# A layer of attention and gated feed-forward: all operations in another order, stack loads issued singly by ScalarE, sums gathered ahead of the values

## The diff under test

The twelve stack loads per round (six for q, six for k) leave SyncE's program. ScalarE issues them, each at a step of its own in a new table. In each of the two gathers per round, the two DMAs of the sums are issued ahead of the four of the values' rows, on a semaphore of their own; the reciprocal waits for the sums alone and the normalization, later, for the values. Nearly every step number is another. The number of operations, their shapes and their buffers stay.

```diff
-GATHER = 16 * 6
+GATHER = 16 * 4
+SUMS = 16 * 2
@@ tables (all others are renumbered in the same way)
-    "load_x": 463, ... "QA": 749, "QA+": 750, "QB": 760, "QB+": 762, "KA": 959, "KA+": 969, "KB": 983, "KB+": 985,
+    "load_x": 497, ... "QA": 649, "QA+": 683, "QB": 714, "QB+": 729, "KA": 946, "KA+": 947, "KB": 949, "KB+": 950,
-    ... "load_q": 869, ... "load_k": 1437,
-    "recip": 3098, "spread": 3209, "spread_read": 3431, "normalize": 3193, ... "store": 3707,
+    "recip": 2922, "spread": 3259, "spread_read": 3445, "normalize": 3198, ... "store": 3662,
+LOAD_AT = [[821, 1009, 1019, 1059, 1061, 1085], [1237, 1251, 1340, 1341, 1369, 1376]]
@@ SyncE
-            def load_terms(stack, part, terms, loaded):
-                for term in terms:
-                    for ab in range(2):
-                        sp.dma_start(rows_of(stack, 2 * term + ab, 0, SLOTS), parts[:, part, ab, :].bitcast(F32)).then_inc(loaded, 16)
-                        if (n := batch_at(AT[name], b, s)) is not None:
-                            own = stack[parity_at(AT[name], par)]
-                            sp.wait_ge(exp_full, past(EXPS * NG * (n - 1)))
-                            sp.wait_ge(qk_hi, 2 * n + i + 1)
-                            load_terms(own, 0, hi_terms, loaded)
-                            sp.wait_ge(qk_lo, 2 * n + i + 1)
-                            load_terms(own, 1, lo_terms, loaded)
+                            for r in range(2):
+                                first, at = 64 * r + 32 * q, 64 * r + 16
+                                sp.dma_start(sums[first:first + 32, :], av_sb[at:at + 33:32, :, :]).then_inc(summed, 16)
                             for j in range(GH):
                                 first, at = 64 * (j // 2) + 32 * q + 16 * (j % 2), 32 * j
                                 sp.dma_start(num[first:first + 16, :, :], av_sb[at:at + 16, :, :]).then_inc(gathered, 16)
-                            for r in range(2):
-                                first, at = 64 * r + 32 * q, 64 * r + 16
-                                sp.dma_start(sums[first:first + 32, :], av_sb[at:at + 33:32, :, :]).then_inc(gathered, 16)
@@ ScalarE
                             act.wait_ge(gathered, past(GATHER * (2 * n + g // 2)))
+                            act.wait_ge(summed, past(SUMS * (2 * n + g // 2)))
+                    for i, (stack, terms, loaded) in enumerate(((q_stack, (0, 2, 1), q_loaded), (k_stack, (0, 1, 2), k_loaded))):
+                        for j, t in enumerate(LOAD_AT[i]):
+                            if (n := batch_at(t, b, s)) is not None:
+                                if j == 0:
+                                    act.wait_ge(exp_full, past(EXPS * NG * (n - 1)))
+                                    act.wait_ge(qk_hi, 2 * n + i + 1)
+                                if j == 4:
+                                    act.wait_ge(qk_lo, 2 * n + i + 1)
+                                nc.scalar.dma_start(rows_of(stack[parity_at(t, par)], 2 * terms[j // 2] + j % 2, 0, SLOTS),
+                                                    parts[:, j // 4, j % 2, :].bitcast(F32)).then_inc(loaded, 16)
@@ VectorE
-                        dve.wait_ge(gathered, 2 * GATHER * (n + 1))
+                        dve.wait_ge(summed, 2 * SUMS * (n + 1))
@@ GpSimd
                     if (n := batch_at(AT["normalize"], b, s)) is not None:
+                        pool.wait_ge(gathered, 2 * GATHER * (n + 1))
                         pool.wait_ge(r_read, 16 * (n + 1))
```

More of the change, by code:

```diff
@@ L42 @@
 AT = {
[3 rows of a table removed]
-    "rope_QA": 679, "rope_QB": 812, "rope_KA": 953, "rope_KB": 1033, "rope_add_q": 1032, "split_q": 832,
-    "split_q_lo": 1043, "load_q": 869, "rope_add_k": 1135, "split_k": 1134, "split_k_lo": 1138, "load_k": 1437,
[4 rows of a table removed]
-    "gather0": 2648, "gather1": 3046, "recip": 3098, "spread": 3209, "spread_read": 3431, "normalize": 3193,
-    "attn_hi": 3301, "attn_lo": 3228, "O0": 3386, "O0+": 3430, "O1": 3432, "O1+": 3433, "read_O0": 3398,
-    "read_O1": 3480, "store": 3707,
[3 rows of a table added]
+    "rope_QA": 710, "rope_QB": 712, "rope_KA": 842, "rope_KB": 859, "rope_add_q": 789, "split_q": 807,
+    "split_q_lo": 861, "rope_add_k": 915, "split_k": 1089, "split_k_lo": 1215, "V0": 818, "V0+": 899, "V1": 845,
[4 rows of a table added]
+    "recip": 2922, "spread": 3259, "spread_read": 3445, "normalize": 3198, "attn_hi": 3298, "attn_lo": 3200, "O0": 3274,
+    "O0+": 3277, "O1": 3284, "O1+": 3304, "read_O0": 3327, "read_O1": 3492, "store": 3662,
 }
 MAX_AT = [
[4 rows of a table removed]
[4 rows of a table added]
 ]
 TURN_AT = [
[4 rows of a table removed]
-]
[L69 to L72, removed]
[4 rows of a table added]
+]
+M_AT = [[1768], [2024], [2202], [2420]]
+HIGH_AT = [[1785], [2086], [2341], [2643]]
+LOW_AT = [[1737], [1977], [2234], [2628]]
+SEND_AT = [[1932, 2007], [2402, 2487], [2493, 2547], [2734, 2898]]
+LOAD_AT = [[821, 1009, 1019, 1059, 1061, 1085], [1237, 1251, 1340, 1341, 1369, 1376]]
 EXP_PE_AT = [
[4 rows of a table removed]
[4 rows of a table added]
 ]
 EXP_AT = [
[4 rows of a table removed]
-]
[L85 to L88, removed]
[4 rows of a table added]
+]
+MASK_AT = [[1938, 1972, 2089, 2175], [2231, 2270, 2362, 2375], [2384, 2561, 2594, 2612], [2627, 2733, 2850, 2851]]
+AV_AT = [[2075, 2076, 2141, 2146], [2269, 2338, 2373, 2404], [2465, 2650, 2671, 2687], [2818, 2840, 2912, 2940]]
+COPY_AT = [[2368], [2624], [2788], [3060]]
+GROUP_TABLES = (MAX_AT, TURN_AT, M_AT, HIGH_AT, LOW_AT, SEND_AT, LOAD_AT, EXP_PE_AT, EXP_AT, MASK_AT, AV_AT, COPY_AT)
 STEPS = sorted({t % SPAN for t in list(AT.values()) + [t for table in GROUP_TABLES for row in table for t in row]})
@@ L238, in layer_kernel @@
         q_loaded, k_loaded = sem("q_loaded"), sem("k_loaded")
-        gathered, recip_done, r_written, r_read = sem("gathered"), sem("recip_done"), sem("r_written"), sem("r_read")
+        gathered, summed, recip_done, r_written, r_read = sem("gathered"), sem("summed"), sem("recip_done"), sem("r_written"), sem("r_read")
         attn_ready, attn_hi, attn_lo = sem("attn_ready"), sem("attn_hi"), sem("attn_lo")
@@ L266, in exp_view, with rows_of @@
             return bank.rearrange("p (h t) -> p h t", h=2)
+        def rows_of(stack, r, slot, slots):
+            return stack[r:P:8, slot:slot + slots, :].rearrange("r h t -> r (h t)").bitcast(F32)
         block = ctx.enter_context(nc.Block())
@@ L276, in _ @@
                 sp.dma_start(raw_of(n), w.rearrange("p c d -> p (c d)")).then_inc(w_in, 16)
-            def rows_of(stack, r, slot, slots):
-                return stack[r:P:8, slot:slot + slots, :].rearrange("r h t -> r (h t)").bitcast(F32)
             def lane_rows(stack, r, slot, slots):
                 return stack[r:P:LANE, slot:slot + slots, :].rearrange("r h t -> r (h t)").bitcast(F32)
-            def load_terms(stack, part, terms, loaded):
-                for term in terms:
-                    for ab in range(2):
-                        sp.dma_start(rows_of(stack, 2 * term + ab, 0, SLOTS), parts[:, part, ab, :].bitcast(F32)).then_inc(loaded, 16)
             def prepare():
@@ L308, in batch @@
                             prepare()
-                    for i, (name, stack, hi_terms, lo_terms, loaded) in enumerate((("load_q", q_stack, (0, 2), (1,), q_loaded),
-                                                                                   ("load_k", k_stack, (0, 1), (2,), k_loaded))):
-                        if (n := batch_at(AT[name], b, s)) is not None:
-                            own = stack[parity_at(AT[name], par)]
-                            sp.wait_ge(exp_full, past(EXPS * NG * (n - 1)))
-                            sp.wait_ge(qk_hi, 2 * n + i + 1)
-                            load_terms(own, 0, hi_terms, loaded)
-                            sp.wait_ge(qk_lo, 2 * n + i + 1)
-                            load_terms(own, 1, lo_terms, loaded)
                     for g in range(NG):
```

## The program it belongs to

```python
x = L0_attn_x                       # (32, 512, 256), float32
xn = layernorm(x)
Q, K, V = xn @ Wq.T + bq, xn @ Wk.T + bk, xn @ Wv.T + bv   # 16 heads of 16
Q, K = rope(Q), rope(K)
scores = where(causal, Q @ K.T / sqrt(16), -1e9)
attn = softmax(scores) @ V          # per batch and head, 512 x 512 scores
a = concat(attn) @ Wo.T + bo
prev = shift_by_one_token(xn)
r = sigmoid((mu_r * xn + (1 - mu_r) * prev) @ W_r.T)
k = (mu_k * xn + (1 - mu_k) * prev) @ W_k.T
out = x + a + r * (square(relu(k)) @ W_v.T)
```

## The kernel as it stood

| | before |
|---|---|
| time, median of 3 | 1991.18 us (1985.02 to 1993.66) |
| profiled execution's own time | 1987.21 us |
| its span | 1985.2 us |
| PE busy | 1894.3 us (95%), 13956 matmuls |
| DVE busy | 1398.1 us (70%) |
| ACT busy | 1160.1 us (58%) |
| POOL busy | 1081.0 us (54%) |
| PE's idle time ahead of the exponentials' score matmuls, in all | 22.9 us, of it 13.0 us until ScalarE's p_second |

### One profiled run, no edit

How to read it: one execution, slowest core, us unless ns; L and a number is a source line. 1 busy time by engine, 2 the same in 40 slices (tenths; PEclk the granted TensorE clock), 3 DMA queues, 4 the chain that set the end, 5 groups by cost and what they waited for, 6 DMA issues and landing times.

```text
span 1985.2 us, 40485 instructions
## 1 busy us (share of the span) xinstructions
PE 1894.3 (95%) x13956; PEld 1279.1 (64%) x13956; DVE 1398.1 (70%) x5046; ACT 1160.1 (58%) x2346; POOL 1081.0 (54%) x974
## 2 busy tenths in 40 slices
PE   3899999999999999999999999999999999999984
PEld 2566666666666666666666666666666666666652
DVE  3577777777767777777776777777777777776760
ACT  2365656566656666666656556656665666665652
POOL 2355656455566455565555565555556645556641
PEclk9899999999999999999999999999999999999987
DMA  6343545443444434454434354444344443445411
GB/s 137 87 97 76 119 105 110 97 100 87 106 108 108 111 87 103 89 121 105 110 88 100 83 120 105 110 95 100 87 110 107 108 111 87 94 99 110 105 47 45
DMA packets 140179, 197.14 MB, mean 99 GB/s; under 512 B 27049, under 2 KB 80425, under 8 KB 139977
## 3 DMA queue, kind: packets, MB, share of 16 engines
q1 hardware_dynamic: 138648, 193.91, 43.6%
q10 hardware_dynamic: 1328, 0.66, 0.2%
HBM read 52.83 MB, written 18.87 MB: 36 GB/s over the span
## 4 chain that ended last, share of the span: by engine, by line
PE 62%; DMA 14%; ACT 6%; DVE 5%; SPq 4%; POOL 4%; issue 4%; ACTq 0%; POOLq 0%; DVEq 0%
PE unit_ps L380 25%; PE av_ps L460 11%; PE exp_ps L446 10%; PE max_ps L430 7%; DMA rec<-rscratch 7%; PE unit_ps L371 7%; POOL num L752 4%; DMA rscratch<-sums 3%; DMA sums<-av_sb 3%; ACT p_first L525 2%; SPq L332 2%; ACT xa_hi L552 2%; DVE max_ps L607 1%; DVE rot L643 1%; DVE tmp L643 1%
## 5 line engine op out<-in xcount | busy, mean ns | idle before, releaser
L607 DVE CUSTOM_DVE_ANT_0 max_ps<-max_ps,causal 128x128 f32<-128x128 f32 (+3 forms) x2048 | 956.4, 516 | 329.9 <-PE max_ps L430 323.7
L446 PE MATMUL exp_ps<-q_stack,k_stack 64*128 64x256 f32 (+2 forms) x2048 | 540.7, 372 | 22.9 <-ACT p_second L525 13.0
L430 PE MATMUL max_ps<-k_stack,q_stack 62*128 62x256 f32 (+2 forms) x2048 | 536.2, 371 | 7.8 <-DMA k_stack<-parts 5.4
L525 ACT ACTIVATE p_first<-exp_ps 128x512 f32<-128x512 f32 x512 | 285.6, 599 | 236.3 <-PE exp_ps L446 232.0
L446 PEld LDWEIGHTS exp_ps<-q_stack,k_stack 64*128 64x128 f32 x2048 | 296.7, 186 | 192.4 <-ACT p_first L525 49.6
L430 PEld LDWEIGHTS max_ps<-k_stack,q_stack 62*128 62x128 f32 x2048 | 292.4, 186 | 185.9 <-issue 89.9
L525 ACT ACTIVATE p_second<-exp_ps 128x384 f32<-128x384 f32 x512 | 230.1, 489 | 193.2 <-PE exp_ps L446 189.8
L607 DVE DVE_READ_ACCUMULATOR2_ANT mx<- 128x1 f32 x2048 | 287.8, 141 | 0.0
L712 POOL TENSOR_SCALAR_AFFINE_SELECT p_first<-p_first 128x512 f32<-128x512 f32 x128 | 81.8, 639 | 349.1 <-ACT p_first L525 349.1
L525 ACT ACTIVATE p_third<-exp_ps 128x512 f32<-128x512 f32 x256 | 144.4, 591 | 80.3 <-PE exp_ps L446 80.1
L729 POOL TENSOR_TENSOR parts<-rot,parts 128x1024 fp32r<-128x1024 f32 x64 | 152.5, 2383 | 58.8 <-ACT parts L566 58.8
(11 more groups left out here) (136 smaller groups left out, 4441.8 us busy)
## 6 DMA issues: line engine op xcount, KB each, us to landing
q_stack<-parts SPq DMA_DIRECT2D x192, 256.0 KB, 5.0
k_stack<-parts SPq DMA_DIRECT2D x192, 256.0 KB, 6.8
x_in<-in_x SPq DMA_DIRECT2D x32, 512.0 KB, 3.8
y<-in_x SPq DMA_DIRECT2D x32, 512.0 KB, 3.8
num<-av_sb SPq DMA_DIRECT2D x256, 64.0 KB
rec<-rscratch SPq DMA_DIRECT2D x32, 512.0 KB, 4.7
out_x<-y SPq DMA_DIRECT2D x32, 512.0 KB, 3.0
q_stack<-negm_hi SPq DMA_DIRECT2D x128, 8.0 KB
```

Of the source, the lines that this page charges most:

```text
L430: last = nc.tensor.matmul(max_ps[:, t % MAX_BANKS, 2 * P * a:2 * P * a + keys], q_stack[par][rows, slot, P * qt:P * qt + P], k_stack[par][ ...
L446: last = nc.tensor.matmul(exp_view(u)[:, h, :], k_stack[par][rows, slot, P * kt:P * kt + P], q_stack[par][rows, slot, q0:S], start=True, s ...
L525: nc.scalar.activation(p_of[kt][:, h0:h0 + heads, :], view, ACT.Exp, scale=DK ** -0.5).then_inc(exp_done, 1)
L607: last = nc.vector.tensor_tensor_reduce(out=max_ps[:, t % MAX_BANKS, col:col + keys], in0=max_ps[:, t % MAX_BANKS, col:col + keys], in1=ca ...
```

## Measured

New time over old: 0.9959, so close to no change.

The changed kernel took 1984.49 us in the median of 22 runs (1979.49 to 1997.69), the kernel before 1993.38 us in 22 runs (1985.02 to 2001.59). The ratio is 0.9959, with an interval of 0.9945 to 0.9973: about 8 us less, 0.4%.

The account below looks back on a forecast made before the run. The prediction took TensorE's matmuls as the mid-run bound. From 1991 us it took 2.4 (end) and 3.2 (switches) and added 1 (ScalarE issues, less idle time closed), giving about 1986 us, range 1958 to 2010 us.

Parts of the forecast that it names:

- TensorE sets the time in the middle of the run: Mid-run rounds: TensorE's matmuls cover 58.02 us of each 58.5 us round.
- The total, 1986 us, within 0.5% of before: Whole kernel: about 1986 us against 1991 us before; chance 0.41 for a time within 0.5%.
- One change of kind fewer at 0.1 us, 3.2 us in all: TensorE's switches from half-array score matmuls to full ones: perhaps one fewer a round, 0.1 x 32 = 3.2 us.
- The new order closes a part of the idle 15 us: TensorE's mid-run waits: shorter ones can give at most about 15 us in 32 rounds; part of that was expected.
- Twelve issues on ScalarE are mostly hidden, 0 to 0.3 us a round: ScalarE, every round: twelve load issues, spread singly, are mostly hidden and cost perhaps 0 to 0.3 us a round.
- The other side: Each of twelve ScalarE issues delays an awaited exponential by 0.1 us: 38 us, 2025 us total; slower by over 0.5%: chance 0.24.
- Freeing SyncE gives nothing in mid-run: SyncE loses 7.2 us of issues a round, but its chain does not hold TensorE in mid-run: no gain there.
- The sums in front give 2.4 us once: Gathers: sums issued four DMAs earlier start 2.4 us earlier, which counts once, at the end of the run.

Follow-up runs that it names:

- the second chip: The changed kernel run again unaltered for a second trace, on another chip: 1977.41 us (10 runs) against 1981.23 us for the kernel before, ratio 0.9970.

## Review

### Why the prediction was right, and which of its terms were not

The main cause of the 8 us: the new order lets the same matmuls follow each other more closely on TensorE, 57.3 us of stream in a round at full clock instead of 58.0. It is the only term that shrank. In the traces the order has 56 changes between kinds of matmul in a round instead of 59, and the steps at these changes take 15.25 us instead of 16.84; within the kinds 0.9 us comes back. That is 0.72 x 32 = 23 us. This belongs to the order and not to who issues the loads. With the new order but the loads issued by SyncE behind the small sends, the steps at changes took the same 15.26 us in the two rounds at full clock, while the kernel was 5.3% slower; with the old order and the loads on ScalarE there were 59 changes, at 17.09 us, and it was 3.2% slower. So neither half paid alone in the placements tried. In the run of the old order ScalarE issued three loads in a row once a round, so that order with all twelve spread singly was not tried.

Waits of TensorE that the same change brings, 1.0 to 1.2 us a round instead of 0.44, take 18 to 24 us back. At full clock that leaves between 5 us gained and 1 us lost, and the one trace on the same chip as that of the kernel before shows no gain there (58.52 us a round against 58.47). So no pair of traces shows the whole 8 us. Over the executions on the second chip the kernels differ by 5.9 us in the mean, of which by estimate about 2 us go with a higher granted clock (0.9822 against 0.9809) and 3.7 us (1.9 to 5.4) do not. The third part of the change, the sums in front of the values, worked against the gain: without it the changed kernel was 4.5 us faster in the mean (interval 1.6 to 7.4 us), on the second chip.

Point by point:

- *TensorE sets the time in the middle of the run.* Right: its matmuls still cover 57.2 of 57.7 to 58.1 us in a good round.
- *The total, 1986 us, within 0.5% of before.* Right: 1984.49 us, ratio 0.9959. That the number fits so well is in part luck: it came out as the difference of two terms, a gain of 23 us and a loss of 18 to 24 us, that were both sized far too small.
- *One change of kind fewer at 0.1 us, 3.2 us in all.* The mechanism was right, the size wrong. There were three fewer, and the stream shrank by 0.72 us a round, 0.24 us for each if the count is all of it: 23 us. The 0.1 us was read from one late start, that of the second full matmul behind a score matmul. It left out that the first one behind a change is late itself. On the timeline of the kernel before, two score matmuls on the two halves of the rows start together:

```profile
940.95 0.50 PE L446 MATMUL exp_ps<-q_stack,k_stack 64*128 64x512 f32 x1
940.95 0.68 PE L430 MATMUL max_ps<-k_stack,q_stack 62*128 62x256 f32 x3
```

  while elsewhere in it a full one starts 0.37 us after the first of the two score matmuls ahead of it, and a later one 0.12 us after another full one. The Trainium skill, page "TensorE: Matmul & The Clock Gate", section "The mechanism", says that a weight load overlaps running matmuls only when their row groups differ. The pair agrees with it. Full ones do not. The weights of one are loaded beside the full matmul that runs from 945.94 to 946.22 us:

```profile
945.95 0.19 PEld L380 LDWEIGHTS unit_ps<-wr_now_hi,xa_lo 128*128 128x128 f32 x1
```

  So what a change costs is taken here from the measured steps alone, and why it costs that is not shown.
- *The new order closes a part of the idle 15 us.* Wrong in sign, and the step of the prediction that failed: TensorE's idle time grew from 0.44 to 1.01 and 1.19 us a round. The waits for the small sends of the negated maximum went from 2.3 to 14.4 and 10.1 us between 200 and 1800 us, and those for ScalarE's exponentials grew as well (next point). Of the sends' waits 8.0 and 5.6 us are where the new order puts a send on SyncE behind the load of y, which itself waits for the output's store to land, and 6.4 and 4.6 us where a send stands behind the read of the sums' reciprocals from DRAM. With only the loads of x and y moved behind these sends the kernel took 1962.09 us, ratio 0.9898; the wait behind y was gone in every round, the other stayed at 5.8 us.
- *Twelve issues on ScalarE are mostly hidden, 0 to 0.3 us a round.* Right in this order, as far as the traces separate it. Issued singly beside a running activation (378 of 384 issues) they leave almost no gap. TensorE's waits for ScalarE grew by 8.7 us in 1600 us in the first trace and by 7.2 us in the second, 0.26 to 0.32 us a round; how much of that is the issues and how much the order was not separated.
- *The other side: each issue delays an exponential, 38 us in all.* It did not happen in this order. With the old order and the loads put in between its exponentials the kernel lost more than that, 1.9 us a round (60.35 against 58.47 us at full clock), 2046.07 us in all, but not by this way. TensorE's waits for exponentials fell there from 10.9 to 4.0 us between 200 and 1800 us; it waited 21.9 us for a copy out of PSUM that stood behind three issues in a row, and 15.7 us for the small sends. Of the 1.9 us 0.8 are a longer stream, for which no cause was sought.
- *Freeing SyncE gives nothing in mid-run.* Wrong, as far as the new order goes: with the loads back on SyncE behind the sends TensorE waited 59.9 us for the sends between 200 and 1800 us and the kernel took 2084.98 us. In the old order freeing SyncE did not help: the waits for the sends were 15.7 us, against 2.3 us with the loads on SyncE.
- *The sums in front give 2.4 us once.* Right in kind at the very end, where TensorE's last long wait was 1.4 us shorter for it, wrong in the total: with the sums behind the values again the kernel took 1971.86 us against 1977.41 us on the same chip, 4.5 us less in the mean (interval 1.6 to 7.4). The forecast counted only the end and put the middle at nothing; there the waits for the small sends were 6.4 us without this part and 10.1 us with it.

What stays open is how the 8 us on the first chip divide between clock and work, since the clock of the kernel before is known there for one execution only, and why the order of the sums' issues moves a wait of the sends.

### What to carry to other kernels

Where TensorE is 98% busy or more its busy time is not a constant: book the distance from start to start under the kinds of the two matmuls, in whole rounds at full clock, and take the total and not the count of changes alone: here steps moved from one row of the table to another, and over half of what the changes lost came back within the kinds. When an order is made tighter for one engine, check on each issuing engine what stands ahead of the smallest transfer that the tight engine needs: a wait of a bulk load that nobody is in a hurry for is inherited by everything behind it. A part of a change that is thought to be worth 2 us deserves a run of its own too; the sums in front looked harmless and cost 4.5 us. Issues that move to a computing engine belong one at a time, each behind an activation longer than itself.

### What was not expected of the hardware

- A DMA issue on ScalarE (0.54 us) runs beside an activation that is already running and holds up only the next one. One at a time it cost next to no gap (the next activation started 0.64 us after one of 0.60 us), three in a row cost 1.42 us.
- The loads landed in 3.3 us in the median from ScalarE, where they took 5.0 and 6.8 us from SyncE. The Trainium skill, page "DMA: Bandwidth & Descriptors", section "Issuing engines are not separate DMA queues", says that issuing from several engines saves only the sequencer's time, which it calls usually small beside the DMA itself. One issue was small here too, 0.54 us against 3.3 us to landing. But SyncE makes its issues one after the other, so twelve more of them, and what they wait for, stand ahead of other transfers. With the loads on SyncE the new order was 5.3% slower than the kernel before. The shorter landing is not the issuer alone: the same loads took 4.4 and 5.6 us from ScalarE in the old order, and 4.0 to 5.1 us from SyncE in the new one.
- Idle time of TensorE went with a lower clock. With 10.8 us of it in a round, every round also had 13.7 us or more at half clock (1.2 GHz), and a round took 72.7 us; with 0.4 to 1.2 us of it, at most 7 of 26 rounds had a slice at that level.
